# Mixture of experts on one core: expert results to separate rows for each choice, bias additions on another engine, eight chunks ahead of the experts

## The chip, the cores and the metric

One core of a Trainium2 chip runs the whole program. The metric is the device time of one execution in microseconds.

## The reference

One transformer layer on `x` of 16 batches × 512 tokens × 128 features, in float32. Attention with 16 heads of 8 features, a residual and a layer norm give x1 (8192 rows). Then a mixture of 8 experts, top 2, each with room for CAP = 320 tokens:

```python
scores, experts = jax.lax.top_k(probs, TOP_K)          # TOP_K = 2
y_fb = gelu(xf @ fw1 + fb1) @ fw2 + fb2                # fallback, all tokens
for e in range(N_EXPERTS):
    ...                                                # keep: first CAP eligible tokens
    fb_mask = fb_mask | overflow                       # no room: fallback instead
    y = jnp.where(overflow[:, None], y_fb, y)
    h = gelu(xf[idx] @ W1[e] + b1[e])
    y_e = h @ W2[e] + b2[e]
    y = y.at[idx].add(y_e * (w_e[idx] * valid)[:, None])
x = layernorm(x1 + y)
```

## The kernel before, in words

The first part (lines 40 to 759, to 846 us) is the attention, batch by batch; SP's queue feeds it (L204 to L266): weights, then for each batch the loads of `z`, single rows of maxima (L236), three copies of q and k (L216) and the stacks loaded back (L226, L227). The change adds to this queue and to Pool's prologue; nothing else of the attention changes.

The second part (`feed_forward`, L787 on) works on 16 chunks of 512 tokens, each four tiles of 128 (ST = 4). `z` holds x1 with the token on the partition.

1. TensorE transposes x1 into `x1T` and computes the router's logits (L1036 to L1060). VectorE finds first and second choices (L1305 to L1321), then for each expert the rank of each token in its queue: TensorE multiplies (`ranks`), VectorE decides who finds room (L1328 to L1355). `over` is 1 for a token without room. ScalarE's two exponentials (L1224, L1225), each side with a load of its activation table, give the scores; VectorE waits for them in step e = 2.
2. Eight one-hot products (L1367 to L1383 on VectorE, `hots` on TensorE) turn ranks into a list of tokens for each expert's slots; L1385 to L1391 make row numbers of it: `from_row` to gather, `to_row` to scatter. Then `rows_done`.
3. Beside this TensorE computes the fallback for EARLY = 6 chunks, in pieces: four first layers (`layer1`) and four second layers (`layer2`) for each chunk. RANK_AT and HOT_AT name the pieces behind which ranks and one-hot products stand. ScalarE applies gelu (L1200) and copies y out of PSUM (`keep_y`, L1206). Pool adds the bias `fb2` to each of these copies (L976), VectorE adds the result where `over` is 1 into `z` (L1397), and SP writes `z` to `sum_rows` in DRAM (L945 for the late chunks, L952 for the early ones).
4. Pool, in program order after the six bias additions: gathers of experts 0 to 5 (L983, three of each), then for each expert three scatters that add into `sum_rows` (L995), with a wait for those of the expert before (L991), and the gather six experts ahead. TensorE transposes the rows, and runs both layers of each expert (L1135, L1160, L1148); VectorE adds `b2` and weighs (L1405 to L1414, `weighed`).
5. After the experts TensorE computes the fallback of the other ten chunks (L1166 to L1174). VectorE adds bias and multiplies by `over` (`late_y`, L1420, L1421).
6. When all scatters have landed, SP loads all sixteen chunks of `sum_rows` into `z` (L956), and only after them issues the output writes (L960), each after a wait for ScalarE's and Pool's half of the chunk (`out_ready`, `out_ready2`). For each chunk VectorE adds the late y (L1426), takes statistics (L1431, L1435); Pool adds epsilon and takes the power −1/2 (`root`, L1017, L1019); VectorE makes the shift (L1441); ScalarE normalises two tiles of the chunk, Pool the other two (L1246, L1024).

The order inside an engine is its program order. VectorE: statistics of chunk k, then the shift of chunk k−1. Pool: root of chunk k, then `normalise` of chunk k−1. ScalarE, which isn't changed in this:

```python
for k in range(EARLY + 1, CHUNKS):
    gelus(place(k), S, fb1)
    keep_y(k - 1)
    if k == CHUNKS - 2:
        for j in range(EARLY // 2):
            normalise(j)
for j in range(EARLY // 2, EARLY):
    normalise(j)
keep_y(CHUNKS - 1)
for j in range(EARLY, CHUNKS):
    normalise(j)
```

Of the kernel before, what the change touches and what calls it, by code (L numbers as in the profile page):

```python
# [12 lines left out]
P = 128  # L13
# [26 lines left out]
def attention(nc, ctx, block, x_dram, wqkv_dram, wout_dram, ident, ident_dram, z, moments, rstd, attn_last, w_r, early_loads):  # L40
# [77 lines left out]
    minus_half_set = sem("minus_half_set")  # L118
    rstd_done = sem("rstd_done")
# [85 lines left out]
    def _(sp):  # L205
# [58 lines left out]
        batches(body)  # L264
        sp.wait_ge(early_in, 16 * len(early_loads))
# [3 lines left out]
    def _(pool):  # L269
# [3 lines left out]
        nc.gpsimd.memset(minus_half[:, :], -0.5).then_inc(minus_half_set, 1)  # L273
        for b in (0, 1):
            nc.gpsimd.memset(v_ones[b][:, :, :, :], 1.0).then_inc(v_ones_set, 1)
# [499 lines left out]
NV = 2  # L775
ROW = E + EXP
EARLY = 6
# [3 lines left out]
HOT_AT = [26, 28, 30, 32, 34, 36, 38, 40]  # L781
AHEAD = 6
WAITING = 4
# [3 lines left out]
def feed_forward(nc, ctx, block, w, ident, z, moments, rstd, attn_last, w_r, fw1, fb1, out_dram):  # L787
# [13 lines left out]
    sum_rows = nc.dram_tensor("sum_rows", [TOK + ET * P, E], F32, kind="Internal").ap()  # L801
# [8 lines left out]
    token_f = sb("token_f", [P, TILES, NV])  # L810
    token_b = sb("token_b", [P, TILES, NV], BF16)
# [8 lines left out]
    zero = sb("f_zero", [P, E])  # L820
# [31 lines left out]
    veps = sb("veps", [P, TILES])  # L852
    minus_half = sb("minus_half", [P, ST])
# [35 lines left out]
    fb_done = sem("fb_done")  # L889
# [9 lines left out]
    sum_ready = sem("sum_ready")  # L899
    sum_out = sem("sum_out")  # L900
    spare_out = sem("spare_out")
    weighed = sem("weighed")
    scatter_out = sem("scatter_out")
    sum_load = [sem(f"sum_load{k}") for k in range(CHUNKS)]
    stats2_done = sem("stats2_done")
    aggr2_done = sem("aggr2_done")
    veps_done = sem("veps_done")
# [11 lines left out]
    sum_view = sum_rows[0:TOK, :].rearrange("(p n) e -> p n e", n=TILES)  # L919
# [5 lines left out]

    @block.sync
    def _(sp):
        for dst, src in ((order[:, :], w["order"]), (upto_f[:, :], w["upto"]), (token_f[:, :, :], w["token_no"]),
# [11 lines left out]
        sp.wait_ge(consts, 2)  # L940
        for t in range(ET):
            sp.dma_start(sum_rows[TOK + t * P:TOK + (t + 1) * P, :], zero[:, :]).then_inc(spare_out, 16)
        for k in range(EARLY, CHUNKS):
            sp.wait_ge(x1_ready, k + 1)
            sp.dma_start(sum_view[:, tiles_of(k), :], z[:, tiles_of(k), 0:E]).then_inc(sum_out, 16)  # L945

# [3 lines left out]
        for k in range(EARLY):  # L950
            sp.wait_ge(sum_ready, k + 1)
            sp.dma_start(sum_view[:, tiles_of(k), :], z[:, tiles_of(k), 0:E]).then_inc(sum_out, 16)  # L952
# [11 lines left out]
    def _(pool):  # L964
        nc.gpsimd.memset(minus_half[:, :], -0.5).then_inc(consts, 1)
        nc.gpsimd.memset(zero[:, :], 0.0).then_inc(consts, 1)
        pool.wait_ge(consts, 2)
        pool.wait_ge(last_eps, 1)
        last = tiles_of(CHUNKS - 1)
        nc.gpsimd.tensor_tensor(rstd[:, last], moments[:, last, 1], minus_half[:, :], ALU.pow).then_inc(last_rstd, 1)  # L970

        def add_fb2(k):

            pool.wait_ge(y_rd, k + 1)
            yb = y_fb[:, tiles_of(k), :]
# [540 lines left out]
```

## Time and profile before

| | |
|---|---|
| median of 3 runs | 1078.39 us (1078.21 to 1079.88) |
| the profiled execution | 1078.82 us, span 1076.9 us |
| mean granted clock of TensorE | 0.981 |
| busy: TensorE, weight loads, VectorE, ScalarE, Pool | 93%, 36%, 79%, 68%, 29% |
| attention, feed-forward | 0 to 846 us, 846 to 1077 us |

Times are in microseconds unless marked ns. PE is TensorE's matmul, PEld its weight load, DVE is VectorE, ACT ScalarE, POOL GpSimd, SP SyncE; a q behind it is the engine's queue. A row of the view in order of time gives start, duration, engine, line, operation, output and inputs with shapes and how many instructions were merged; in brackets the idle time of the engine before them and what ended it. PEclk is the granted clock of TensorE as a share of full speed. Releasers are inferred from semaphore events.

### The profile page before, as it was taken

What the parts mean: (1) busy time and instruction counts of PE and PEld (TensorE: products, weight loads), DVE (VectorE), ACT (ScalarE), POOL (GpSimd) and SP (SyncE); (2) the same over time, 40 slices, a digit from 0 to 9 for tenths busy, and PEclk for the clock granted to TensorE, in tenths of its full rate; (3) what the DMA queues carried; (4) which work ended last, traced back from release to release, by engine and by line L of the source; (5) the groups of instructions that cost most, each with busy time, mean ns of one, the idle gap of its engine ahead of it and who ended that gap; (6) DMA issues with size and microseconds to landing.
All of it is one profiled execution on the core that took longest, in us unless ns stands there. A gap on an engine that the chain in (4) does not pass through costs nothing. (4 is left out here: it accounts for less than half of the span.)

```text
span 1076.9 us, 19194 instructions
## 1 busy us (share of the span) xinstructions
PE 999.5 (93%) x7032; PEld 387.3 (36%) x7032; DVE 850.3 (79%) x1860; ACT 736.3 (68%) x1406; POOL 307.8 (29%) x310
## 2 busy tenths in 40 slices
PE   4799999999999999999999999999999877599994
PEld 1123333332333233233333233333322445477773
DVE  3798888989898988989898989889894679612176
ACT  2057878787887878787778878787878653043446
POOL 4102132130303031230303031321001003776588
PEclk9999999999999999999999999999999999789997
DMA  3824354526244343536253443535100454222255
GB/s 129 224 60 144 56 147 96 143 75 134 97 102 133 67 136 75 154 77 153 89 110 115 84 135 66 146 91 136 16 12 2 127 176 166 70 42 28 22 157 156
DMA packets 103213, 111.76 MB, mean 104 GB/s; under 512 B 14160, under 2 KB 88144, under 8 KB 103120
## 3 DMA queue, kind: packets, MB, share of 16 engines
q1 hardware_dynamic: 98128, 103.64, 36.3%
q0 software_dynamic: 4992, 6.90, 3.5%
q8 instruction: 56, 0.92, 0.4%
q14 instruction: 37, 0.30, 0.1%
HBM read 57.61 MB, written 52.10 MB: 102 GB/s over the span
## 5 line engine op out<-in xcount | busy, mean ns | idle before, releaser
L646 DVE TENSOR_REDUCE neg_max<-max_ps 128x1 f32<-128x512 f32 x1024 | 657.0, 679 | 102.4 <-PE max_ps L405 99.6
L531 ACT ACTIVATE probs<-ring_ps 128x512 f32<-128x512 f32 x1024 | 545.9, 601 | 140.6 <-PE ring_ps L423 140.4
L405 PE MATMUL max_ps<-k_main,q_main 64*128 64x512 bf16 x1024 | 387.9, 393 | 12.4 <-DMA k_tail<-qk_rows 6.0
L423 PE MATMUL ring_ps<-q_tail,k_tail 64*128 64x512 bf16 x1024 | 316.3, 379 | 1.0 <-DMA q_tail<-max_part 0.9
L413 PE MATMUL ring_ps<-q_main,k_main 64*128 64x512 bf16 x1024 | 312.1, 382 | 1.5 <-ACT probs L531 0.6
L434 PE MATMUL pv_ps<-probs,v_ones 128*32 128x512 f32 x2048 | 272.8, 605 | 0.8 <-ACT probs L531 0.8
L413 PEld LDWEIGHTS ring_ps<-q_main,k_main 64*128 64x128 bf16 x1024 | 67.5, 94 | 273.9 <-ACT probs L531 231.0
L405 PEld LDWEIGHTS max_ps<-k_main,q_main 64*128 64x128 bf16 x1024 | 95.9, 94 | 123.6 <-DVE neg_max L646 70.5
L291 POOL CAST part<-whole 128x512 bf16<-128x512 f32 x28 | 17.0, 606 | 370.2 <-ACT whole L547 370.2
L423 PEld LDWEIGHTS ring_ps<-q_tail,k_tail 64*128 64x128 bf16 x1024 | 95.4, 95 | 11.6 <-DMA q_tail<-max_part 2.1
L303 POOL TENSOR_TENSOR rstd<-moments,attn_minus_half 128x4 f32<-128x4 f32 x15 | 15.5, 1033 | 208.3 <-DVE moments L698 208.3
L434 PEld LDWEIGHTS pv_ps<-probs,v_ones 128*32 128x32 f32 x2048 | 40.4, 108 | 88.9 <-ACT probs L531 55.4
L1079 PE MATMUL h_ps<-x1T,fw_sb 128*128 128x512 f32 x128 | 61.5, 614 | 0.7 <-ACT hidden L1200 0.7
L1200 ACT ACTIVATE hidden<-h_ps,fb_sb 128x512 f32<-128x512 f32 x64 | 43.1, 687 | 26.6 <-PE h_ps L1079 26.5
L360 PE MATMUL ring_ps<-xT,w_qkv 128*128 128x512 f32 x64 | 39.8, 707 | 7.6 <-ACT whole L547 6.3
L1093 PEld LDWEIGHTS y_ps<-fw_sb,hidden 128*128 128x128 f32 x352 | 45.1, 206 | 4.8 <-issue 4.8
L1093 PE MATMUL y_ps<-fw_sb,hidden 128*128 128x128 f32 x352 | 46.2, 291 | 0.0
L580 ACT COPY out_raw<-pv_ps 128x512 f32<-128x512 f32 x64 | 37.9, 592 | 10.7 <-PE pv_ps L434 10.6
L379 PE MATMUL ring_ps<-ident,out_raw 128*128 128x128 f32 x256 | 42.0, 286 | 0.8 <-ACT out_raw L580 0.8
L995 POOL DMA_INDIRECT sum_rows<-gathered,to_row x24 | 37.3, 1553 | 18.6 <-DMA sum_rows<-gathered,to_row 12.8
L278 POOL TENSOR_TENSOR rest<-whole,part 128x512 f32<-128x512 f32 x32 | 36.9, 1155 | 18.8 <-ACT whole L547 16.5
L976 POOL TENSOR_TENSOR y_fb<-y_fb,fb_sb 128x512 f32<-128x512 f32 x6 | 24.8, 4139 | 60.7 <-ACT y_fb L1206 60.7
(176 smaller groups left out, 900.9 us busy)
## 6 DMA issues: line engine op xcount, KB each, us to landing
qk_rows<-part SPq DMA_DIRECT2D x96, 384.0 KB, 3.3
q_main<-qk_rows SPq DMA_DIRECT2D x64, 256.0 KB
k_main<-qk_rows SPq DMA_DIRECT2D x64, 256.0 KB
x_rows<-z SPq DMA_DIRECT2D x16, 272.0 KB, 3.3
x_stage<-in_L_attn_x POOLq DMA_DIRECT2D x16, 256.0 KB, 3.5
z<-in_L_attn_x SPq DMA_DIRECT2D x16, 256.0 KB, 5.6
sum_rows<-z SPq DMA_DIRECT2D x16, 256.0 KB, 4.3
z<-sum_rows SPq DMA_DIRECT2D x16, 256.0 KB, 5.1
```

Of the source, the lines that this page charges most:

```text
L360: nc.tensor.matmul(bank, w_qkv[:, qk * E:(qk + 1) * E], xT[c][:, :], start=True, stop=True).then_inc(misc_wr, 1)
L379: last = nc.tensor.transpose(bank[:, t * P:(t + 1) * P], out_raw[g % 2][:, t * P:(t + 1) * P], ident[:, :])
L405: nc.tensor.matmul(max_ps[:, n % BANKS, :], q_main[c][rows, pair, t * P:(t + 1) * P], k_main[c][rows, pair, :], start=True, stop=True).the ...
L413: nc.tensor.matmul(exp_bank(n), k_main[c][rows_of(j % 2), 2 * g + j // 2, t * P:(t + 1) * P], q_main[c][rows_of(j % 2), 2 * g + j // 2, :] ...
L423: nc.tensor.matmul(exp_bank(n), k_tail[c][rows_of(j % 2), 2 * g + j // 2, t * P:(t + 1) * P], q_tail[c][rows_of(j % 2), 2 * g + j // 2, :] ...
L434: mm = nc.tensor.matmul(pv_ps[VW * j:VW * (j + 1), :], v_ones[v_slot][:, t, g * GROUP + j, :], probs[u % 2][:, j, :], start=(t == 0), stop ...
L531: nc.scalar.activation(probs[u % 2][:, j, :], exp_bank(n), ACT.Exp, scale=SCALE).then_inc(exp_done, 1)
L580: nc.scalar.copy(out_raw[g % 2][:, :], pv_ps[:, :]).then_inc(raw_done, 1)
L646: nc.vector.tensor_reduce(neg_max[pair // HP][:, parity_of(slot), pair % HP, t:t + 1], max_ps[:, n % BANKS, :], AX.X, ALU.max, negate=True ...
L1079: nc.tensor.matmul(h_ps[:, f, :], fw1[:, f * P:(f + 1) * P], x1T[:, k, :], start=True, stop=True).then_inc(h_wr, 1)
L1093: mm = nc.tensor.matmul(bank[:, t * P:(t + 1) * P], hidden[place(k) % 2][:, f, t * P:(t + 1) * P], fw2[:, f, :], start=(f == 0), stop=(f = ...
L1200: nc.scalar.activation(hidden[at % 2][:, f, 0:width], h_ps[:, f, 0:width], ACT.Gelu, bias=bias[:, f:f + 1]).then_inc(h_rd, 1)
```

## The change

- `sum_rows` gets two rows for each token, one for its first choice and one for its second, and a spare row for each unused slot. The attention's SP queue zeroes them, 512 KB in each batch. An expert's result is written to the row of its choice, without accumulation and without the wait for the scatters before. Row numbers: the second choice counts tokens from TILES on (`second`, `dest`).
- EARLY goes from 6 to 8, HOT_AT to every third piece.
- The bias additions leave Pool: VectorE adds `fb2` to early chunks and, times `over`, straight into `z` for late ones; ScalarE multiplies late y by `over` in four activations.
- The writes of `z` to `sum_rows` go. SP loads for each chunk the rows of both choices into a ring of four in `x1T`, two loads for each chunk, and issues the output writes between the loads. VectorE adds both to `z` (`add_choices`).
- Epsilon moves from Pool to VectorE. Statistics, root and shift are done for two chunks together (ROOTS: seven pairs, then two single chunks).
- The exponentials stand before the first `keep_y`, VectorE's wait for them in step e = 3.

```diff
@@ attention, SP @@
             rows(b, c, 1)
+            if b == 0:
+                sp.wait_ge(zero_set, 1)
+            each = 2 * TILES // BATCH
+            sp.dma_start(choice_rows[:, b * each:(b + 1) * each, :], zero[:, :].unsqueeze(1).to_broadcast([P, each, E])
+                         ).then_inc(choice_zeroed, 16)
             if b < BATCH - 2:
                 parts_to_dram(b + 2, c)
@@ constants @@
-EARLY = 6
+EARLY = 8
-HOT_AT = [26, 28, 30, 32, 34, 36, 38, 40]
+HOT_AT = [26, 29, 32, 35, 38, 41, 44, 47]
+SINGLE = 2
+PAIRED = (CHUNKS - SINGLE) // 2
+ROOTS = [(2 * j, 2 * j + 2) for j in range(PAIRED)] + [(k, k + 1) for k in range(2 * PAIRED, CHUNKS)]
+RING_LOADS = 4
@@ feed_forward @@
+    def loaded(k, c):
+        return x1T[:, 2 * (k % RING_LOADS) + c, :].rearrange("p (t e) -> p t e", t=ST)
@@ SP @@
-        for k in range(CHUNKS):
-            sp.dma_start(z[:, tiles_of(k), 0:E], sum_view[:, tiles_of(k), :]).then_inc(sum_load[k], 16)
-        for k in range(CHUNKS):
-            sp.wait_ge(out_ready, k + 1)
-            sp.wait_ge(out_ready2, k + 1)
-            sp.dma_start(out_view[k], result[:, tiles_of(k), :]).then_inc(out_out, 16)
+        for k in range(CHUNKS + RING_LOADS):
+            if k < CHUNKS:
+                if k >= RING_LOADS:
+                    sp.wait_ge(sums_added, k - RING_LOADS + 1)
+                for c in range(2):
+                    sp.dma_start(loaded(k, c), choice_view[c, :, tiles_of(k), :]).then_inc(sum_load[k % RING_LOADS], 16)
+            if k >= RING_LOADS:
+                n = k - RING_LOADS
+                sp.wait_ge(out_ready, n + 1)
+                sp.wait_ge(out_ready2, n + 1)
+                sp.dma_start(out_view[n], result[:, tiles_of(n), :]).then_inc(out_out, 16)
@@ Pool @@
-            if e > 0:
-                pool.wait_ge(scatter_out, 16 * ET * e)
...
-                                        compute_op=ALU.add).then_inc(scatter_out, 16)
-        for k in range(EARLY):
-            add_fb2(k)
+                                        in_=gathered[0:n, s, 0:E], in_offset=None).then_inc(scatter_out, 16)
+        def root(j):
+            first, end = ROOTS[j]
+            ts = slice(first * ST, end * ST)
+            pool.wait_ge(aggr2_done, j + 1)
+            nc.gpsimd.tensor_tensor(rstd[:, ts], moments[:, ts, 1], minus_half[:, 0:(end - first) * ST], ALU.pow).then_inc(rstd2_done, 1)
+        for j in range(len(ROOTS)):
+            root(j)
+            if j > 0:
+                for k in range(*ROOTS[j - 1]):
+                    normalise(k, j - 1)
+        normalise(CHUNKS - 1, len(ROOTS) - 1)
@@ ScalarE, keep_y @@
+            act.wait_ge(over_done, 1)
+            for t in range(ST):
+                tile = k * ST + t
+                ins = nc.scalar.activation(y_fb[:, tile, :], y_e[(k - EARLY) % 2][:, t * P:(t + 1) * P], ACT.Identity,
+                                           scale=over[:, tile:tile + 1])
@@ VectorE, before the experts @@
         for k in range(EARLY):
-            dve.wait_ge(fb_done, k + 1)
...
+            dve.wait_ge(y_rd, k + 1)
+            yb = y_fb[:, tiles_of(k), :]
+            step(vec.tensor_tensor(yb, yb, fb2[:, :].unsqueeze(1).to_broadcast([P, ST, E]), ALU.add))
+            add_over(k, lambda tile: y_fb[:, tile, :])
+        for k in range(EARLY, CHUNKS):
+            ins = add_over(k, lambda tile: fb2[:, :])
+        step(ins)
@@ VectorE, the tail @@
+        def add_choices(k):
+            dve.wait_ge(sum_load[k % RING_LOADS], 32 * (k // RING_LOADS + 1))
+            zb = z[:, tiles_of(k), 0:E]
+            step(vec.tensor_tensor(zb, zb, loaded(k, 0), ALU.add))
+            vec.tensor_tensor(zb, zb, loaded(k, 1), ALU.add).then_inc(sums_added, 1)
+            dve.wait_ge(sums_added, k + 1)
+            if k >= EARLY:
+                dve.wait_ge(y_rd, k + 1)
+                step(vec.tensor_tensor(zb, zb, y_fb[:, tiles_of(k), :], ALU.add))
+        def statistics(first, end):
+            for k in range(first, end):
+                add_choices(k)
+                for tile in range(k * ST, (k + 1) * ST):
+                    ins = vec.bn_stats(stats2[:, tile, :], z[:, tile, 0:E])
+            step(ins)
+            for tile in range(first * ST, end * ST):
+                ins = vec.bn_aggr(moments[:, tile, :], stats2[:, tile, :])
+            step(ins)
+            ts = slice(first * ST, end * ST)
+            vec.tensor_scalar(moments[:, ts, 1], moments[:, ts, 1], EPS, None, ALU.add).then_inc(aggr2_done, 1)
+        for j, (first, end) in enumerate(ROOTS):
+            statistics(first, end)
+            if j > 0:
+                scale_and_shift(j - 1)
+        scale_and_shift(len(ROOTS) - 1)
```

`add_over` is VectorE's former L1396 to L1398 for one chunk, with the addend as an argument.

## Rows read from the trace of the kernel before

**Rows 1.** Stages in the view by stretches (PE, PEld, DVE, ACT, POOL busy; PEclk).

```profile
900.00:932.00 32.00, 23.14 (x220) 19.31 (x217) 30.91 (x43) 4.61 (x7) 17.67 (x2) 0.84 0.40 149
...
932.00:952.00 20.00, 9.14 (x33) 5.87 (x32) 3.15 (x12) 5.49 (x12) 14.72 (x15) 0.66 0.38 99
```

**Rows 2.** Waits of SP's queue, 1015 to 1077 us (total, times, longest).

```profile
SPq L960 <- ACT y_fb L1246: 28.0, 15, 17.8
```

**Rows 3.** The sixteen output writes of L960: duration min/median/max in ns.

```profile
L960 SPq DMA_DIRECT2D out<-y_fb x16: 372/372/435, 1052.9 to 1072.8; - x16
```

**Rows 4.** DVE in order of time, 848 to 932 us.

```profile
877.73 0.69 DVE L1336 TENSOR_REDUCE r<-logits 128x64 f32<-128x512 f32 x1 [4.07 <-ACT r L1225]
...
926.72 1.24 DVE L1386 SCALAR_TENSOR_TENSOR row_f<-found 128x24 f32<-128x24 f32 x1
...
927.99 0.18 DVE L1387 TENSOR_SCALAR from_f<-row_f 128x24 f32<-128x24 f32 x1
...
928.68 3.50 DVE L1397 SCALAR_TENSOR_TENSOR z<-y_fb,r,z 128x128 f32<-128x128 f32 x13
```

**Rows 5.** The eight products of L1378: duration min/median/max in ns.

```profile
L1378 DVE TENSOR_TENSOR one_hi<-is_hi,token_b x8: 946/950/2017, 897.4 to 924.6; 128x768 bf16<-128x768 bf16 x8
```

**Rows 6.** POOL around the first gathers, in order of time.

```profile
933.15 1.98 POOL L976 TENSOR_TENSOR y_fb<-y_fb,fb_sb 128x512 f32<-128x512 f32 x1 [5.24 <-ACT y_fb L1206]
...
935.30 1.17 POOL L983 DMA_INDIRECT gathered<-x_rows,from_row  x1 [0.17 <-issue]
...
938.06 0.92 POOL L983 DMA_INDIRECT gathered<-x_rows,from_row  x1 [0.30 <-issue]
```

**Rows 7.** PE: first expert's transposes, second layers of experts 0 and 1.

```profile
940.62 0.96 PE L1135 MATMUL tr_ps<-ident,gathered 128*128 128x128 f32 x3 [8.16 <-DMA gathered<-x_rows,from_row]
...
951.75 2.96 PE L1148 MATMUL y_ps<-w_sb,hidden 128*128 128x128 f32 x24
...
957.47 2.97 PE L1148 MATMUL rank_ps<-w_sb,hidden 128*128 128x128 f32 x24
```

**Rows 8.** The 24 scatters of L995: duration min/median/max in ns.

```profile
L995 POOL DMA_INDIRECT sum_rows<-gathered,to_row x24: 1425/1566/1919, 957.9 to 1019.6; - x24
```

**Rows 9.** ACT: copies of chunks 12 and 13, first normalisations.

```profile
1044.53 0.59 ACT L1206 COPY y_fb<-y_ps 128x512 f32<-128x512 f32 x1 [2.88 <-PE y_ps L1093]
...
1051.54 0.59 ACT L1206 COPY y_fb<-rank_ps 128x512 f32<-128x512 f32 x1 [2.88 <-PE rank_ps L1093]
...
1052.02 2.42 ACT L1246 ACTIVATE y_fb<-z,shift,rstd 128x128 f32<-128x128 f32 x6
```

**Rows 10.** The sixteen loads of L956: duration min/median/max, then landing.

```profile
L956 SPq DMA_DIRECT2D z<-sum_rows x16: 359/752/1059, 1022.6 to 1034.2; - x16
...
DMA to landing us min/median/max: 3.0/5.1/5.5
```

**Rows 11.** DVE on one late chunk, 1047 to 1051 us.

```profile
1047.34 0.68 DVE L1420 TENSOR_TENSOR y_fb<-y_fb,fb_sb 128x512 f32<-128x512 f32 x1
...
1049.64 0.87 DVE L1431 BATCH_NORM_STATS2 stats<-z 128x6 f32<-128x128 f32 x4
...
1050.55 0.38 DVE L1435 BATCH_NORM_AGGREGATE moments<-stats 128x2 f32<-128x6 f32 x4
```

**Rows 12.** POOL in the tail: one normalisation, then its last chunk.

```profile
1047.22 1.85 POOL L1024 TENSOR_SCALAR y_fb<-z,rstd,shift 128x128 f32<-128x128 f32 x2
...
1069.61 0.23 POOL L1017 TENSOR_SCALAR veps<-moments 128x4 f32<-128x4 f32 x1
...
1069.92 1.04 POOL L1019 TENSOR_TENSOR rstd<-veps,minus_half 128x4 f32<-128x4 f32 x1
...
1070.96 1.73 POOL L1024 TENSOR_SCALAR y_fb<-z,rstd,shift 128x128 f32<-128x128 f32 x4
```

**Rows 13.** SP's queue in one batch of the attention.

```profile
128.14 3.71 SPq L236 DMA_DIRECT2D q_tail<-max_part  x6
...
134.91 8.77 SPq L216 DMA_DIRECT2D qk_rows<-part  x6
```

More of the change, by code:

```diff
@@ L37, with attention @@
 EPS = 1e-5
[L40 removed]
+def attention(nc, ctx, block, x_dram, wqkv_dram, wout_dram, ident, ident_dram, z, moments, rstd, attn_last, w_r, early_loads, choice_rows, zero):
     def sb(name, shape, dt):
@@ L273, in _ @@
         nc.gpsimd.memset(minus_half[:, :], -0.5).then_inc(minus_half_set, 1)
+        nc.gpsimd.memset(zero[:, :], 0.0).then_inc(zero_set, 1)
         for b in (0, 1):
@@ L965, in _ @@
         nc.gpsimd.memset(minus_half[:, :], -0.5).then_inc(consts, 1)
-        nc.gpsimd.memset(zero[:, :], 0.0).then_inc(consts, 1)
-        pool.wait_ge(consts, 2)
+        pool.wait_ge(consts, 1)
         pool.wait_ge(last_eps, 1)
         last = tiles_of(CHUNKS - 1)
[L970 to L975, printed above, removed]
-            nc.gpsimd.tensor_tensor(yb, yb, fb2[:, :].unsqueeze(1).to_broadcast([P, ST, E]), ALU.add
-                                    ).then_inc(fb_done, 1)
+        nc.gpsimd.tensor_tensor(rstd[:, last], moments[:, last, 1], minus_half[:, 0:ST], ALU.pow).then_inc(last_rstd, 1)
         def gather(e):
@@ L1026, in normalise @@
             last.then_inc(out_ready2, 1)
-        for k in range(CHUNKS):
-            root(k)
-            if k > 0:
-                normalise(k - 1)
-        normalise(CHUNKS - 1)
+        for j in range(len(ROOTS)):
[4 more added lines that the diff above has]
+        normalise(CHUNKS - 1, len(ROOTS) - 1)
     @block.tensor
@@ L1219, in _ @@
             gelus(k, S, fb1)
-            keep_y(k - 1)
             if k == 1:
@@ L1240, in _ @@
             gelus(EARLY + e, CAP, b1[:, e, :])
+        root_of = [j for j, (first, end) in enumerate(ROOTS) for _ in range(first, end)]
         def normalise(k):
-            act.wait_ge(shift2_done, k + 1)
+            act.wait_ge(shift2_done, root_of[k] + 1)
             for tile in range(k * ST, k * ST + NORM_TILES):
@@ L1354, in _ @@
         slots_of(EXP - 1)
-        step(vec.tensor_scalar(over[:, :], free[:, :], -1.0, 1.0, ALU.mult, ALU.add))
+        vec.tensor_scalar(over[:, :], free[:, :], -1.0, 1.0, ALU.mult, ALU.add).then_inc(over_done, 1)
+        dve.wait_ge(over_done, 1)
         vec.tensor_reduce(slot_c[:, 0, :], slot_of[:, :, :], AX.X, ALU.max)
@@ new lines, in _ @@
+        vec.scalar_tensor_tensor(dest[:, :], found[:, 1, :], float(2 * TILES), found[:, 0, :], ALU.mult, ALU.add)
+        vec.scalar_tensor_tensor(row_f[:, :], found[:, 1, :], float(TILES), found[:, 0, :], ALU.mult, ALU.add)
+        step(vec.tensor_scalar(second[:, :], found[:, 0, :], float(TILES), float(-TILES), ALU.is_gt, ALU.mult))
+        vec.scalar_tensor_tensor(to_f[:, :], dest[:, :], -1.0, miss[:, :], ALU.add, ALU.add)
+        step(vec.scalar_tensor_tensor(from_f[:, :], row_f[:, :], -1.0, second[:, :], ALU.add, ALU.add))
@@ L1390, in _, with add_over @@
+        step(vec.tensor_scalar(from_f[:, :], from_f[:, :], 0.0, None, ALU.max))
         vec.tensor_copy(from_row[:, :], from_f[:, :])
         vec.tensor_copy(to_row[:, :], to_f[:, :]).then_inc(rows_done, 1)
+        def add_over(k, addend):
+            for tile in range(k * ST, (k + 1) * ST):
+                ins = vec.scalar_tensor_tensor(z[:, tile, 0:E], addend(tile), over[:, tile:tile + 1], z[:, tile, 0:E],
+                                               ALU.mult, ALU.add)
+            return ins
@@ L1393, in _ @@
+        dve.wait_ge(ld_fb, N_FB)
         dve.wait_ge(x1_out, 16 * CHUNKS)
         for k in range(EARLY):
-            dve.wait_ge(fb_done, k + 1)
-            for tile in range(k * ST, (k + 1) * ST):
-                ins = vec.scalar_tensor_tensor(z[:, tile, 0:E], y_fb[:, tile, :], over[:, tile:tile + 1], z[:, tile, 0:E],
-                                               ALU.mult, ALU.add)
-            ins.then_inc(sum_ready, 1)
+            dve.wait_ge(y_rd, k + 1)
+            yb = y_fb[:, tiles_of(k), :]
+            step(vec.tensor_tensor(yb, yb, fb2[:, :].unsqueeze(1).to_broadcast([P, ST, E]), ALU.add))
+            add_over(k, lambda tile: y_fb[:, tile, :])
```

127 lines of the change are left out of this document (41 added, 86 removed).

## The prediction, made before the change was run

> **What bounds the kernel now.** I read the page first. TensorE is busy for 93% of the span there, but that is an average over the attention, where nothing that matters here changes, and the feed-forward part after 846 us, where everything does. So I went on to the view by stretches. From 900 to 932 us the granted clock is 0.84 of full speed, from 932 to 952 only 0.66, and there TensorE works 9.14 of 20 us [rows 1]: it waits for the experts' rows. Its first expert transposes start at 940.62, after 8.16 us of idle time that a gather ended [rows 7]. The gathers are late for a reason that the order in time shows: VectorE has the row numbers ready when it starts L1397 at 928.68 [rows 4], but Pool's queue still holds the last bias addition (933.15, 1.98 us), and the first gather starts at 935.30 [rows 6]. After the experts TensorE runs without gaps to about 1062 us, and then come 15 us of normalising and writing. The third thing to see is SP's queue: its first output write waited 17.8 us for ScalarE's first normalisation [rows 2], which stands in ScalarE's program behind the copy of chunk 13 (1051.54, then L1246 at 1052.02) [rows 9]. In this kernel that wait is harmless, since all loads were issued before it, between 1022.6 and 1034.2 [rows 10].
>
> The profiled execution took 1078.82 us, 1.92 more than its span of 1076.9; the median of the runs is 1078.39. I make the sum in the span's own time and add 1.9. About 0.2% (2.2 us) is what a measurement of this kernel can tell from no change.
>
> **The front, which gets faster.** VectorE waits 4.07 us for ScalarE's exponentials [rows 4]. They now run before the first copy of y, and the step that needs them comes one expert later; rank products on TensorE take a little of it back (gaps of some 0.35 us), so I take −3.7. The slowest one_hi product took 2.02 us instead of 0.95 [rows 5] beside a Pool addition that is gone: −1.1. L1386 took 1.24 us, beside another Pool addition, and L1387, of the same size, 0.18 [rows 4]: −1.05. Three small steps are added to the row numbers: +0.35. So they are ready 5.5 us earlier, at 923.2, and Pool, with nothing ahead of the gathers, starts them at 923.4 and not at 935.3. From the first gather to the third are 2.76 us [rows 6], from there to the transposes 2.56 [rows 6, 7]: expert 0 is there at 928.7.
>
> TensorE gets there later than that. Its last one-hot product comes before 926.7 [rows 4], now about 921; behind it stand one first layer and two second layers of a chunk, one and a half chunks of 7.01 us (the distance of two copies) [rows 9]: 921 + 10.6 = 931.6. The experts start then, 9.0 us earlier. From the first transposes to the second layer of expert 0 it took 11.13 us, with a wait and at a reduced clock [rows 1, 7]; at full clock an expert takes 5.72 [rows 7], and with two more transposes and a copy I take 7.4: 939.0 instead of 951.75, −12.7.
>
> Two things could take some of that back. VectorE's bias additions now lie beside the gathers: 64 at 3.50/13 = 0.27 us [rows 4] and 8 of 0.7 [rows 11], 23 us in all. The row shows little: the gather that ran beside L1397 took 1.17 us, its undisturbed neighbour 0.92 [rows 6]; for the nine gathers that come first in line 0 to 2.2 us, and I take 0.7, as only part of them lies beside. The Trainium skill says more, in "SBUF — State Buffer", section "SBUF: two separate sides": VectorE and GpSimd share a pair of ports under an exclusive lock, and an operation of VectorE that holds it blocks GpSimd altogether, so that descriptors of Pool's transfers are not written. By that rule the gathers would wait out 23 us of additions and the run would end near 1126 us; the row's quarter speaks against it, the measurement decides. Second, scatters 0 and 1 stand ahead of gathers 6 and 7 on Pool. A scatter took 1.57 us [rows 8]; without accumulation it is between that and a gather's 0.95; gather 7 would be 0 to 4 us late, I take 0. VectorE's additions end near 946 and hold up expert 0's result (y at 942), but only scatter 0 needs that. So the experts come 12.0 us earlier.
>
> After the experts there are eight chunks instead of ten: −14.0. The copy of chunk 13 then starts at 1051.54 − 12.0 − 14.0 = 1025.5. It is now four activations; six take 2.42 us [rows 9], so 1.6. TensorE ends near 1036, 26 us earlier than before. Scatters no longer wait for each other and end between 990 and 1005, well before that.
>
> **The tail, which gets slower.** Here lies the decision. SP now issues, in one order: loads of chunk k (two for each chunk), then the output write of chunk k−4, then loads of k+1. A write holds the loads behind it. The loads of chunk 5 stand behind the write of chunk 0, and that waits for ScalarE's first normalisation, as before [rows 2]. So only chunks 0 to 4 can be summed early, and the tail starts at 1025.5 + 1.6 + 0.8 = 1027.9.
>
> It then goes round a ring. VectorE does statistics in pairs, and shift j−1 comes after the statistics of pair j. The pair (2j, 2j+1) needs loads 2j+1, behind write 2j−4, which needs shift j−2 and Pool's normalisation of chunk 2j−4, which stands behind root j−1, which needs the statistics of pair j−1. So no two pairs overlap. One round, after the statistics of a pair:
> - Pool's power of eight columns: not in the trace. Four take 1.04, a cheap operation of the same size 0.23 [rows 12]; if only the rest doubles, 1.85. Bounds 1.04 (nothing doubles) to 2.08. I take 1.85.
> - Pool's two tiles of the old chunk: 1.73 for four [rows 12], 0.88; beside additions of VectorE up to 1.85 [rows 12].
> - The write's issue, 0.37 [rows 3], two load issues (0.36 to 1.06 each) and landing, 3.0 to 5.1 [rows 10]: 3.7 to 7.6. Both ends belong to other conditions, one load on empty queues and sixteen in a row; two loads behind a write are nearer the first, so 4.7.
> - VectorE: two additions of 0.72, statistics 0.9, aggregates of two chunks 0.8, the new epsilon step 0.2 [rows 11]: 3.35. From chunk 8 on a third addition, 0.72.
> - Three semaphores: 0.2.
>
> That is 11.0 us, and 11.7 from chunk 8 on. The first half round (write, loads, VectorE: 8.0) ends at 1035.9 for pair (4, 5). Then 1046.9, 1058.6, 1070.3, 1082.0 for pair (12, 13). Chunk 15, behind write 10, comes alone: 1.85 + 0.88 + 4.7 + 0.1 + 3.7 = 11.2, 1093.2. After it: power 1.04, shift 0.2, two chunks on Pool 1.75, and 4.2 from Pool's last instruction to the end of the span (1072.7 to 1076.9) [rows 12], together 7.3 with semaphores: 1100.5, with 1.9 **1102 us**.
>
> All low ends together (round 9.2, tail start 1.5 earlier) give 1091; all high ends (round 14, start 6 later) about 1130.
>
> **Free edits.** Sixteen writes of zeros, 512 KB each, stand in SP's queue after L236; in a batch SP has issued L236 at 131.85 and waits until 134.91 for L216 [rows 13], so the writes fill a gap of 3 us. If that cover is gone, the writes of L216 and the loads after them slip by up to 3 us; below zero nothing is possible, as no work leaves the attention. I take 0. The zeroed writes and loads that leave SP in the feed-forward part, the larger constant table and the zero row's memset wait for nobody. Scatters without order gain nothing at the end: loads 5 on wait for ScalarE anyhow.
>
> **Rivals.**
> - **The ring does not bind** (faster). Place: write 0 ahead of loads 5. If loads ran ahead of the writes, VectorE would keep pace behind TensorE, which ends at 1036: copy 1.6, one addition, statistics and aggregates 2.0, power, shift and normalising 3.0, end 4.2, some 1048, with 1.9 about **1050 us**. It decides where a round takes under 6.3 us: there 1102 − 5 × (11.0 − 6.3) is the time before. For it: no engine is full in the tail. Against: the waiting write of [rows 2], and 9.2 as the lowest sum of a round. Chance 0.08.
> - **The early start is not reached**: gathers or scatter 0 starved by VectorE, or idle time at a reduced clock as in [rows 1]. Then only the 14.0 remain, and the tail starts 12 us later: **1114 us**. For it: the 1.17 of [rows 6]. Against: its size. Chance 0.12.
> - **The zeros collide** with the attention's loads; half a microsecond for each batch gives 1102 + 8 = **1110 us**. Against: the empty gap of [rows 13]. Chance 0.04.
> - The change does what it says as far as rows and order go; that unordered scatters shorten anything is what I doubt.
>
> **How the numbers follow.** Forecast 0.76, with 1091 to 1118 as its own range. The predicted time is that of the forecast. The range reaches from 1088 to 1119: it takes in the two slower rivals and leaves out the faster one and the extremes. Faster 0.08, within 0.2% 0.02 (a round near 6.3), slower 0.90.
>
> **What would show it.** Right: in the changed trace the first gather starts near 923 and the experts near 932; TensorE ends near 1036 and 60 us of tail follow, in which VectorE, Pool, ScalarE and SP each stand idle for most of the time; VectorE waits for a load, SP for Pool, Pool for VectorE, in rounds near 11 us for a pair; loads of chunk 5 are issued right after the first write. Wrong: loads of chunk 5 issued before ScalarE's first normalisation, or writes going out in quick succession.

## The result and the profile after

The changed kernel takes 1108.51 us (median of 4, 1108.04 to 1109.17) against 1078.30 (1077.30 to 1079.88) for the kernel before, a ratio of 1.0279 [1.0261, 1.0297]: slower by 30.2 us. The forecast of 1102 lies 6.5 below it, the range holds it. The profiled execution took 1108.04 us, its span 1105.8, 2.2 less.

The view by stretches of the changed kernel, with the columns of [rows 1] (busy time of PE, PEld, DVE, ACT, POOL; PEclk; DMA share; GB/s):

```profile
900.00:932.00 32.00, 29.77 (x260) 22.26 (x258) 30.98 (x55) 10.59 (x16) 8.14 (x6) 1.00 0.28 100
932.00:952.00 20.00, 13.08 (x60) 9.06 (x59) 13.89 (x50) 7.47 (x15) 16.65 (x12) 0.92 0.14 29
...
981.00:1040.00 59.00, 58.44 (x336) 42.36 (x334) 16.51 (x61) 27.59 (x57) 14.30 (x15) 1.00 0.25 79
1040.00:1106.00 66.00, 6.28 (x32) 6.08 (x32) 34.70 (x136) 15.98 (x40) 24.07 (x35) 0.56 0.43 129
```

Two things answer to [rows 1]. From 900 to 932 us TensorE is busy for 29.77 us instead of 23.14, at the full clock instead of 0.84: the front has become faster. VectorE no longer waits for the exponentials (4.07 us before [rows 4]), the slowest of the eight one_hi products takes 0.95 us instead of 2.02 [rows 5], and the small step of 1.24 us [rows 4] takes 0.18. And the last line is new: for 66 us no engine is busy for much more than half of the time, and TensorE for a tenth. The attention ends at 846 us as before, so the loss lies in this tail.

The order in time of SP's queue in the tail shows the order that it was given, loads of two chunks ahead and then write by write:

```profile
996.50 5.89 SPq L962 DMA_DIRECT2D x1T<-sum_rows  x10
1034.40 0.39 SPq L967 DMA_DIRECT2D out<-y_fb  x1
1034.83 1.00 SPq L962 DMA_DIRECT2D x1T<-sum_rows  x2
...
1044.57 0.39 SPq L967 DMA_DIRECT2D out<-y_fb  x1
1045.00 0.99 SPq L962 DMA_DIRECT2D x1T<-sum_rows  x2
...
1055.34 0.39 SPq L967 DMA_DIRECT2D out<-y_fb  x1
```

The loads of chunks 0 to 4 go out at 996.50. Those of chunk 5 go out at 1034.83, right behind the first write, which waited since 1002 for a normalisation. VectorE and Pool then go round with SP. First VectorE's first sum of the pairs (4, 5) to (8, 9), with the idle time before it in brackets, then Pool's roots:

```profile
1038.70 0.69 DVE L1431 TENSOR_TENSOR z<-z,x1T 128x512 f32<-128x512 f32 x1 [24.09 <-DMA x1T<-sum_rows]
...
1049.02 0.69 DVE L1431 TENSOR_TENSOR z<-z,x1T 128x512 f32<-128x512 f32 x1 [4.37 <-DMA x1T<-sum_rows]
...
1060.20 0.69 DVE L1431 TENSOR_TENSOR z<-z,x1T 128x512 f32<-128x512 f32 x1 [4.95 <-DMA x1T<-sum_rows]
```

```profile
1041.99 1.64 POOL L1008 TENSOR_TENSOR rstd<-moments,minus_half 128x8 f32<-128x8 f32 x1 [25.68 <-DVE moments L1448]
...
1052.31 2.09 POOL L1008 TENSOR_TENSOR rstd<-moments,minus_half 128x8 f32<-128x8 f32 x1 [6.96 <-DVE moments L1448]
...
1064.21 2.08 POOL L1008 TENSOR_TENSOR rstd<-moments,minus_half 128x8 f32<-128x8 f32 x1 [8.08 <-DVE moments L1448]
...
1075.76 2.08 POOL L1008 TENSOR_TENSOR rstd<-moments,minus_half 128x8 f32<-128x8 f32 x1 [7.74 <-DVE moments L1448]
```

From root to root are 10.32, 11.90 and 11.55 us: the ring, with 11.0 and 11.7 forecast. Who waited for whom from 1000 to 1106 us, in the waits of SP and of VectorE (total, times, longest):

```profile
SPq L966 <- POOL y_fb L1013: 61.7, 10, 13.1
...
SPq L967 <- ACT y_fb L1245: 19.3, 3, 18.9
```

```profile
DVE z L1431 <- DMA x1T<-sum_rows: 56.8, 9, 24.1
```

[Rows 2] had SP's long wait for ScalarE too, 17.8 us, with nothing behind it that anybody needed. Now loads stand behind it, and VectorE stands idle for 56.8 us until loads land.

The other place to see is Pool's queue in the front, against [rows 6], and beside it VectorE's last block of additions:

```profile
922.34 1.25 POOL L982 DMA_INDIRECT gathered<-x_rows,from_row  x1 [72.85 <-DVE to_row L1393]
...
934.43 1.45 POOL L982 DMA_INDIRECT gathered<-x_rows,from_row  x1 [0.30 <-issue]
936.19 0.91 POOL L982 DMA_INDIRECT gathered<-x_rows,from_row  x1 [0.31 <-issue]
937.40 0.99 POOL L982 DMA_INDIRECT gathered<-x_rows,from_row  x1 [0.30 <-issue]
938.70 6.77 POOL L982 DMA_INDIRECT gathered<-x_rows,from_row  x1 [0.31 <-issue]
945.78 0.91 POOL L982 DMA_INDIRECT gathered<-x_rows,from_row  x1 [0.30 <-issue]
```

```profile
936.16 8.49 DVE L1397 SCALAR_TENSOR_TENSOR z<-fb_sb,r,z 128x128 f32<-128x128 f32 x32
944.69 0.42 DVE L1416 TENSOR_TENSOR gathered<-y_ps,b_sb 128x256 f32<-128x256 f32 x1
```

The first gather starts 13 us earlier than before; 11.9 were forecast. But eight of them take 1.25 to 1.52 us instead of 0.92, and the eleventh, issued while VectorE runs 32 additions in one go, takes 6.77 and ends 0.8 us after that block. TensorE waits for it, and its clock falls:

```profile
932.00 0.58 PE L1125 MATMUL tr_ps<-ident,gathered 128*128 128x128 f32 x3
...
941.51 2.97 PE L1138 MATMUL y_ps<-w_sb,hidden 128*128 128x128 f32 x24
948.28 0.69 PE L1125 MATMUL logit_ps<-ident,gathered 128*128 128x128 f32 x3 [3.81 <-DMA gathered<-x_rows,from_row]
948.90 4.01 PE L1150 MATMUL h_ps<-gatheredT,w_sb 128*128 128x320 f32 x8
952.76 2.96 PE L1138 MATMUL rank_ps<-w_sb,hidden 128*128 128x128 f32 x24
```

The second layers of experts 0 and 1 start at 941.51 and 952.76, 11.25 us apart instead of the 5.72 of [rows 7]. Behind the idle time L1150 takes 4.01 us where its neighbours take 2.42, at a mean granted clock of 0.92 in this stretch.

### The profile page after: what moved, and what is told of

The parts are those of the page before. It is cut to its first block and busy times, and to the rows that moved or that the text cites. A ratio compares the mean times of both kernels' runs of the same rounds, so it can differ in the third digit from the quotient of the medians.

```text
span 1105.8 us, 19251 instructions
## 1 busy us (share of the span) xinstructions
PE 998.1 (90%) x7032; PEld 385.7 (35%) x7032; DVE 869.3 (79%) x1923; ACT 740.7 (67%) x1430; POOL 263.8 (24%) x281
## 5 line engine op out<-in xcount | busy, mean ns | idle before, releaser
L1431 DVE TENSOR_TENSOR z<-z,x1T 128x512 f32<-128x512 f32 x16 | 11.0, 688 | 56.8 <-DMA x1T<-sum_rows 56.8
L982 POOL DMA_INDIRECT gathered<-x_rows,from_row x24 | 32.3, 1347 | 79.9 <-DVE to_row L1393 72.9
L1245 ACT ACTIVATE y_fb<-z,shift,rstd 128x128 f32<-128x128 f32 x32 | 13.3, 485 | 49.9 <-DVE shift L1453 49.9
```

Of the source, the lines that this page charges most:

```text
L982: pool.indirect_dma_start(out=gathered[0:n, s, :], out_offset=None, in_=x1_rows, in_offset=bass.IndirectOffsetOnAxis(ap=from_row[0:n, s:s ...
```

## The experiments

Each ran beside the kernel before on one chip, and its ratio is to that; but not all ran on the same chip. The kernel before took 1079.56 us beside the first four, 1079.83 beside the next four and 1078.75 beside the last three, against 1078.30 beside the changed kernel. So a difference in us between runs of two groups carries up to 1.5 us that no edit made. The feed-forward part, too, starts at another time in each profiled execution, from 845.3 to 848.1 us. The expectations call the gather that is shut out the twelfth; in order of time it is the eleventh. Where an edit changes the number of lines, later lines carry a number one to three off. Before the first four, the theory was: write 0 ahead of loads 5 costs most; statistics in pairs lengthen the ring; the additions beside the gathers cost some microseconds; the unordered scatters bring nothing.

**Loads first.** SP issues all loads as the ring's sums free it, then the writes.

```diff
-        for k in range(CHUNKS + RING_LOADS):
-            if k < CHUNKS:
+        for k in range(CHUNKS):
...
-            if k >= RING_LOADS:
-                n = k - RING_LOADS
+        for n in range(CHUNKS):
```

> The order on SP alone is undone: all loads are issued first (each still waits for its place in the ring of four), the sixteen output writes after them. Nothing else changes. Theory (a write holds the loads behind it): the rounds vanish, TensorE still ends near 1043, and the tail behind it is about as long as before the change, 14 us; 1057 us (1052 to 1064). Rival (the tail is long because of what it holds: two loads, wider powers, a third addition, each dear in itself): 1085 or more. Rival (ScalarE's late start of normalising alone sets the end): no change within 5 us of 1108.

Measured: 1060.15 us (1059.15 to 1060.73), 0.9807 [0.9786, 0.9829]. This one order costs the change 48.4 us; with it put right, the change is a gain of 1.9%. VectorE in the tail, by lines, from 1000 to 1053 us (busy, mean ns, idle before):

```profile
L1430 DVE TENSOR_TENSOR z<-z,x1T 128x512 f32<-128x512 f32 x16 | 11.6, 728 | 0.6
L1429 DVE TENSOR_TENSOR z<-z,x1T 128x512 f32<-128x512 f32 x16 | 10.9, 682 | 8.6 <-DMA x1T<-sum_rows 8.6
```

The waits for loads shrink from 56.8 us in nine waits to 8.6 in one, the wait for the first load. In this stretch VectorE is busy for 49.09 of 53 us, TensorE for 43.42: now VectorE's own work bounds the tail.

**Statistics chunk by chunk**, the write order as in the change.

```diff
-SINGLE = 2
+SINGLE = CHUNKS
```

> Statistics, root and shift for each chunk alone instead of for pairs; SP's order with its ring stays. Theory: a load then stands behind the write of a chunk whose shift is four chunks old, so rounds of about 10.4 us overlap four deep and VectorE's own work, 3.9 us for a late chunk and 3.1 for an early one, sets the pace: 1089 us (1083 to 1096). Rival (the ring is slow whatever the grouping, since SP holds the loads until ScalarE starts): 1105 or more. Rival (more powers on Pool cost more than they free): above 1108.

Measured: 1087.43 us (1084.62 to 1088.99), 1.0059 [1.0041, 1.0077]. Pool's late roots now start 3.64 us apart:

```profile
1056.87 1.45 POOL L1008 TENSOR_TENSOR rstd<-moments,minus_half 128x4 f32<-128x4 f32 x1 [0.86 <-DVE moments L1448]
1060.52 1.45 POOL L1008 TENSOR_TENSOR rstd<-moments,minus_half 128x4 f32<-128x4 f32 x1 [0.86 <-DVE moments L1448]
1064.16 1.45 POOL L1008 TENSOR_TENSOR rstd<-moments,minus_half 128x4 f32<-128x4 f32 x1 [0.86 <-DVE moments L1448]
```

Two chunks take 7.28 us instead of a round of 11.55 to 11.90. With single chunks the ring is four stages deep, and once it runs, VectorE is its bound and not the transfer: from 1030 us on it waits for loads only twice, 25.2 us in all, of which 23.8 are the wait for the loads behind the first write. So it takes both, the write ahead of the loads and the pairs, to make the long rounds; the late start of the tail (first write at 1034.68) remains in this run, which still is no faster than the kernel before. (Single chunks with the loads first were not run.)

**The 32 additions behind the experts**, the rest as in the change.

```diff
-        for k in range(EARLY, CHUNKS):
-            ins = add_over(k, lambda tile: fb2[:, :])
-        step(ins)
...
             ins.then_inc(weighed, 1)
+        for k in range(EARLY, CHUNKS):
+            ins = add_over(k, lambda tile: fb2[:, :])
+        step(ins)
```

> The 32 additions of the bias into the late chunks of z go on VectorE from ahead of the experts to behind them. Theory (they hold up the twelfth gather, 6.77 us instead of 1.4, which keeps TensorE waiting 3.8 us and then runs expert 2 at a low clock): the experts end 5 us earlier, and as the tail starts from there, 1103.5 us (1102 to 1105). Rival (the gather is held by its own queue): 1108.5 within 1.

Measured: 1104.35 us (1102.47 to 1105.32), 1.0215 [1.0190, 1.0240], 4.2 less than the change. The gathers from the ninth to the eighteenth take 0.90 to 0.95 us, and the transposes of the fourth expert's rows (945.99) wait for nothing. The shut-out gather is real, and so is its price. In Pool's queue something else stands behind the experts; it matters in a later run:

```profile
987.89 8.97 POOL L992 DMA_INDIRECT sum_rows<-gathered,to_row  x1 [2.98 <-DVE gathered L1420]
997.17 0.97 POOL L992 DMA_INDIRECT sum_rows<-gathered,to_row  x1 [0.30 <-issue]
```

**The scatters in order again.**

```diff
             pool.wait_ge(weighed, e + 1)
+            if e > 0:
+                pool.wait_ge(scatter_out, 16 * ET * e)
```

> The wait of a scatter for those of the expert before is put back; the scatters still write plainly to separate rows. Theory (in this kernel nothing at the end waits for the scatters, since the tail starts with ScalarE's first normalisation): 1108.5 within 1.5. Rival (free order is a gain that the tail hides in part): 1111 or more, by 1.8 us for each of several scatters that wait for a landing.

Measured: 1109.41 us (1108.61 to 1110.57), 1.0267 [1.0243, 1.0290]. The last scatter is issued at 1001.62 instead of 994.37 and the loads begin at 1003.74, and the end does not move: what the change says it does with the order works, and it buys nothing while chunk 5 waits for ScalarE. (Whether it buys something with the loads first wasn't tried.)

**Normalisations earlier on ScalarE.** It does those of chunks 0 and 1 behind the copy of chunk 11 and of 2 and 3 behind that of 13.

```diff
+            if k == CHUNKS - 4:
+                normalise(0)
+                normalise(1)
             if k == CHUNKS - 2:
-                for j in range(EARLY // 2):
-                    normalise(j)
+                normalise(2)
+                normalise(3)
```

> SP's order stays; on ScalarE the normalisations of chunks 0 and 1 go behind the copy of chunk 11, those of 2 and 3 stay behind that of 13. Theory (the start and the rounds add up: pair (4, 5) comes 14 us earlier, but write 2 still waits for the copy of chunk 13, so one round is saved): 10.3 us less than the changed kernel, 1098 us (1095 to 1101). Rival (the start alone moves the end): 14 us less, 1094.5. Rival (only the rounds count, the start is covered by them): 1108.5 within 1.5.

Measured: 1096.89 us (1095.85 to 1099.77), 1.0154 [1.0133, 1.0176], 11.6 less than the change. The two groups of runs differ by 1.5 us, so the number alone does not part the theory's 10.3 from the rival's 14; the order in time does. The first write goes out at 1022.68 instead of 1034.40, and the root of pair (4, 5) starts 11.4 us earlier (1030.62), but that of pair (6, 7) only 7.7 (1044.58), as write 2 waits for the normalisations behind the copy of chunk 13; the last root starts 8.1 us earlier. That copy comes 2.3 us later in this execution than in the changed kernel's (1034.77), so the edit is worth some 10.4 us there: the start counts, less one round, as the theory has it.

**A pause after every four of the 32 additions**, ahead of the experts as in the change.

```diff
         for k in range(EARLY, CHUNKS):
-            ins = add_over(k, lambda tile: fb2[:, :])
-        step(ins)
+            step(add_over(k, lambda tile: fb2[:, :]))
```

> The 32 additions stay ahead of the experts, with a wait of VectorE for itself behind every four. Theory (a gather gets its turn in the pauses of VectorE; 32 additions without one shut it out): the twelfth gather takes about 1.5 us and the time is that of the version with the additions behind the experts, 1104.5 us (1103 to 1106). Rival (additions shut gathers out however they are spaced): 1108.5 within 1.

Measured: 1103.63 us (1100.94 to 1105.09), 1.0225 [1.0201, 1.0248], 4.9 less than the change, for seven waits more. VectorE does the same additions in the same place; no gather from the ninth on takes more than 1.06 us, and that one is the eleventh:

```profile
937.18 1.06 POOL L982 DMA_INDIRECT gathered<-x_rows,from_row  x1 [0.30 <-issue]
```

The copy of chunk 13 starts 110.1 us after the first gather in the changed kernel, 104.5 here and 104.6 with the additions behind the experts: the shut-out gather costs 5.6 us up to there. So it is not the additions that shut a gather out but their coming without a pause.

**Loads first and the additions behind the experts**, the two edits above together.

> Loads first, and the 32 bias additions behind the experts. Theory (the experts end 4 us earlier, scatters and loads with them, and the tail is of the same length): 1056 us (1054 to 1058). Rival (the additions now stand ahead of VectorE's tail, which bounds it): 1060 or more.

Measured: 1063.59 us (1063.33 to 1065.17), 0.9853 [0.9831, 0.9875]. A miss: 7.6 above the forecast and 3.4 above the loads-first run alone. The rival named there (the additions stand ahead of VectorE's tail and lengthen it) gave the right time. But the order in time of Pool and SP shows another cause:

```profile
987.37 8.97 POOL L990 DMA_INDIRECT sum_rows<-gathered,to_row  x1 [2.97 <-DVE gathered L1418]
996.65 0.97 POOL L990 DMA_INDIRECT sum_rows<-gathered,to_row  x1 [0.30 <-issue]
```

```profile
1000.07 37.91 SPq L961 DMA_DIRECT2D x1T<-sum_rows  x32
```

VectorE's block runs from 987.02 to 995.50 and then waits 8.05 us for the first load. It was not in VectorE's way; it shut out the first scatter of the last expert, and the loads, which wait for all scatters, began at 1000.07 instead of 996.92, as much later as the run took longer. The third experiment had the same scatter (8.97), without a price as its tail waited for ScalarE.

**Six chunks ahead instead of eight**, with loads first; the loads of chunk 3 then wait for a first layer that reads the same buffer.

```diff
-EARLY = 8
+EARLY = 6
-HOT_AT = [26, 29, 32, 35, 38, 41, 44, 47]
+HOT_AT = [26, 28, 30, 32, 34, 36, 38, 40]
...
+            elif 2 * k >= EARLY:
+                sp.wait_ge(h_wr, FC * (place(2 * k + 1) + 1))
```

> Loads first, and six chunks ahead of the experts instead of eight, with the one-hot products at the pieces of before; SP's loads of chunk 3 wait for the first layer of chunk 7, whose place they take. Theory (the two chunks filled a wait for gathers that stays empty now, so they come back behind the experts): TensorE ends 14 us later and the time is 1073 us (1069 to 1076). Rival (the gathers gate the experts anyway and TensorE has slack behind them): 1060 within 3.

Measured: 1076.60 us (1074.67 to 1078.70), 0.9967 [0.9956, 0.9979], 0.6 above the expected band. With six chunks ahead the loads-first kernel takes 16.4 us more and is within 0.3% of the kernel before. From 932 to 952 us TensorE again works only 9.26 of 20 us, at a granted clock of 0.59, much as in [rows 1], but not for the same reason. The edit makes VectorE's block one of 40 additions, as ten chunks are late now (934.90 to 945.48); the ninth gather, issued at 937.42, takes 8.84 us and ends 0.8 us behind the block, and TensorE waits 6.56 us for these rows. TensorE ends at 1063.6 instead of 1043.4, 20.2 us later and not 14; 1.9 of these are a later first gather (924.62 against 922.75). How much of the 16.4 us belongs to the two chunks and how much to the longer block, no run separates.

To settle the miss, three runs, all with loads first, differ only in where the 32 additions stand and whether they pause. **Spread:** two chunks of additions behind the weighting of each of the first four experts.

```diff
             ins.then_inc(weighed, 1)
+            for k in range(EARLY + 2 * e, min(EARLY + 2 * e + 2, CHUNKS)):
+                step(add_over(k, lambda tile: fb2[:, :]))
```

> All 22 free loads ahead of the writes, as in the run with loads first (1060.15 us), and the 32 additions of the fallback's second bias no longer in one block: two chunks of them behind the weighting of each of the first four experts, where VectorE has idled 3.8 to 5.1 us per expert. Theory (the 32 additions without a pause cost by keeping Pool's gathers and scatters out, wherever they stand, 6.77 us of a gather ahead of the experts and 8.97 us of a scatter behind them): the loads begin about 992 instead of 996.9, and 1055.5 us (1053.5 to 1057.5). Rival (the run with loads first and the additions behind the experts lost its 3.4 us because of something else, such as where TensorE's last chunks come, not by the scatter kept waiting): 1060 or more.

Measured: 1055.88 us (1053.94 to 1057.45), 0.9778 [0.9759, 0.9797]. No transfer is shut out any more (the longest, beside the additions, takes 1.75 us), and the loads begin 3.5 us earlier than in the loads-first run (996.92):

```profile
993.43 38.40 SPq L961 DMA_DIRECT2D x1T<-sum_rows  x32
```

**Behind the experts, with pauses:** the run that missed, with one difference.

```diff
         for k in range(EARLY, CHUNKS):
-            ins = add_over(k, lambda tile: fb2[:, :])
-        step(ins)
+            step(add_over(k, lambda tile: fb2[:, :]))
```

> The run with loads first and the additions behind the experts (1063.59 us), its one difference a semaphore wait after every four of the 32 additions. They still stand ahead of VectorE's tail and still take some 9 us. Theory (a scatter that got in only when the additions had ended cost that run its time: 8.97 us instead of 0.97): the last scatters take up to 1.5 us each, the loads begin about 994 instead of 1000.07, and 1057.5 us (1056 to 1059.5). Rival (the additions cost as VectorE's own work ahead of a tail that VectorE bounds): 1063.5, no change.

Measured: 1055.55 us (1055.19 to 1056.23), 0.9780 [0.9763, 0.9796], 8.0 less than without pauses, a little better than expected. Pool and SP at the same place:

```profile
987.04 1.63 POOL L990 DMA_INDIRECT sum_rows<-gathered,to_row  x1 [2.98 <-DVE gathered L1418]
988.98 0.97 POOL L990 DMA_INDIRECT sum_rows<-gathered,to_row  x1 [0.31 <-issue]
```

```profile
992.38 38.04 SPq L961 DMA_DIRECT2D x1T<-sum_rows  x32
```

The scatter takes 1.63 us instead of 8.97, and the loads begin 7.7 us earlier. VectorE's block takes 9.37 us instead of 8.48, and its tail begins right behind it (996.09). The same work of VectorE in the same place now costs 8.0 us less, so the rival does not account for the miss. That the additions, now directly ahead of the tail, still cost a little is open.

**Ahead of the experts, with pauses.** The edit is that of the sixth experiment.

> Loads first (1060.15 us) and the additions where the change has them, ahead of the experts, with a wait after every four. Theory (no gather waits 6.77 us, so experts, scatters, loads and TensorE's last chunks all come some 5 to 7 us earlier and VectorE's gap-free tail with them): 1055 us (1053 to 1057). Rival (with the loads first the tail is bound by something that does not move with the experts): 1059 to 1061.

Measured: 1053.74 us (1052.78 to 1055.65), 0.9770 [0.9752, 0.9787], the lowest median, 25.0 us below the kernel before on its chip and 54.8 below the change; the intervals of the last three runs overlap, so which place for the additions is best isn't shown.

```profile
989.42 37.69 SPq L961 DMA_DIRECT2D x1T<-sum_rows  x32
```

Against the loads-first run (996.92, 1060.15 us) loads and end move together in all three: loads 3.5, 4.5 and 7.5 us earlier, the median 4.3, 4.6 and 6.4, the span of the profiled execution itself 3.1, 4.4 and 7.8. Part of this was there before the additions: the first gather starts at 922.75 in the loads-first run and at 924.41, 921.50 and 920.75 in these.

## Why the prediction was right, and where it was off

| step | forecast | measured |
|---|---|---|
| row numbers ready, first gather | 923.2, 923.4 | 922.05, 922.34 |
| first expert transposes | 931.6 | 932.00 |
| second layer of expert 0 | 939.0 | 941.51 |
| gathers slowed by additions, whole effect | 0.7 | 8.6 |
| copy of chunk 13 starts | 1025.5 | 1032.47 |
| first write | 1027.9 | 1034.40 |
| statistics of pair (4, 5) done | 1035.9 | 1041.9 |
| rounds | 11.0, then 11.7 | 10.3, then 11.9, 11.6, 11.8 |
| statistics of pair (12, 13) done | 1082.0 | 1087.4 |
| statistics of chunk 15 done | 1093.2 | 1098.8 |
| end of the span | 1100.5 | 1105.8 |

**The structure held**, in both directions. The front became faster by the steps named, TensorE was handed two chunks less after the experts, and all of it was lost to one order: write 0 ahead of loads 5, with the pairs making the rounds long. The loads-first run shows the order as a cause, the early normalisations show the start of the tail, and the run without pairs shows the rounds. The rival "the ring does not bind" put 1050 on what would be if loads ran ahead of the writes; the run that makes them do so gave 1060.15, with the shut-out gather's price still in it, and 1053.74 without it. What bounds the tail there is not what the rival had, VectorE keeping pace behind TensorE, but VectorE's own work (busy for 49.09 of 53 us in the loads-first run).

**The step that failed in size** is one term of the front: "I take 0.7, as only part of them lies beside". From row to row: the first eight gathers, slowed, made TensorE wait 1.27 and 1.84 us, and the gather of 6.77 put 11.25 us in place of 5.72 between the experts 0 and 1, 5.5 more, together 8.6. The start was 0.4 late, and the way to expert 0's second layer, without its waits, took 6.4 and not 7.4. So 8.6 + 0.4 − 1.0, less the 0.7 that were in the sum, is 7.3, against 7.0 by which the copy of chunk 13 was late. Two runs without the shut-out gather bear out its part, 5.6.

The forecast took its bound from a misread row. The gather of 1.17 us (935.30 [rows 6]) did not run beside the additions shown in [rows 4], which go on to 934.01 (20 in all) and were over by then. It ran beside the last four, which VectorE did by themselves after a wait:

```profile
935.16 1.14 DVE L1397 SCALAR_TENSOR_TENSOR z<-y_fb,r,z 128x128 f32<-128x128 f32 x4 [1.15 <-POOL y_fb L976]
```

So 0.25 us was the price of a block of four, and the first eight gathers of the changed kernel, beside such blocks with one wider addition ahead of each, paid 0.33 to 0.60. What a long series does stood in the trace before as well: [rows 1] has Pool busy for 17.67 us with two bias additions, and one of the six took 16.44 us where the shortest took 1.26:

```profile
L976 POOL TENSOR_TENSOR y_fb<-y_fb,fb_sb x6: 1262/1625/16437, 875.8 to 933.2; 128x512 f32<-128x512 f32 x6
```

It began at 910.25, in the middle of VectorE's one-hot products, which have no idle time from 894.76 to 925.56, and ended 1.1 us after them. That is the picture of the gather of 6.77; that one cause makes both isn't shown. At the start of the block of 32 two gathers took only 0.91 and 0.99; the third was kept out. The chance of 0.12 for "the early start is not reached" priced all of it away (1114); the truth was a little over half of that.

The Trainium skill's page "SBUF — State Buffer", section "SBUF: two separate sides", had been weighed there: an exclusive lock on a shared pair of ports. That page of the Trainium skill has the lock held for one instruction and, for an operation with two SBUF inputs such as these additions, only against a GpSimd operation that reads SBUF; that the gathers would wait out all 23 us (some 1126 us by it, an estimate) was the forecast's own extension. The traces agree that Pool can be kept out altogether, but for a whole block and not for one instruction of 0.27 us: gathers waited for its end for 6.77 us (32 additions) and 8.84 (40), a scatter for 8.97 (32). They do not bear out the 23 us: the additions of the early chunks, between which VectorE waits, let gathers through at 1.25 to 1.52 us, and a pause after every four brought the gather of 6.77 to 1.06 and the scatter of 8.97 to 1.63. That it is the lock that keeps Pool out isn't shown by any run; that the block without a pause does, and pauses end it, is.

**Terms that offset.** Four activations of the late copy took 1.14 us, not 1.6. The power of eight columns took 2.08 in most rounds, the high bound and not 1.85, but 1.64 in the first, where VectorE's next addition began 0.33 us behind the root's start (1042.32) and not 0.10 ahead of it as in the second; four columns take 1.01 where VectorE idles and 1.45 beside its additions (in the run without pairs). So what was added to the estimate is at least in part company and not columns. Write, loads and landing took 4.30 us the first time and 4.45 to 4.86 in the rounds against 4.7, VectorE's part 3.20 against 3.35. From the copy of chunk 13 to the end of the span were 73.3 us against 75.0, so the tail made good 1.7 of the 7.0 that the front was late. (The high end of a round, put at 14, is 15.1 with the 1.85 us that the forecast's list allows for Pool's tiles; nothing rested on it.) TensorE ended at 1052.3 and not at 1036: gelu of chunk 15 stands behind ScalarE's normalisations in its program, and in the ring those wait 6.88 us for a shift. VectorE asks for that chunk's y only at 1096.57, so it cost nothing.

**Edits costed at nothing** were free: the attention ends at 846 us with the zero writes in it, and the scatters, 0.97 us each without accumulation instead of 1.57 [rows 8], gain nothing in the changed kernel, with order or without.

## What to carry to other kernels

In a queue that issues in order, ask of each waiting transfer what stands behind it: a write that waits for the end of a chain must not stand ahead of the loads that start the chain, however short its own issue. Where several stages form a ring, count how many items fit into it at a time; pairing items to save instructions can leave one in flight, and then latencies add up that had been hidden. And where one engine issues indirect transfers beside another's long series of small instructions, look at the longest of those transfers, not at their mean: here a wait after every four additions, for nothing else than the pause, was worth 5 to 8 us. The trace of the kernel before had one long operation of that kind already, a Pool addition of 16.44 us.

## What the runs showed that had not been expected

- A series of additions on VectorE without a wait kept one indirect transfer of Pool out until its end: 32 of them (8.49 us) a gather for 6.77 us (0.92 undisturbed) and a scatter for 8.97 (0.97), 40 of them (10.58 us) a gather for 8.84. Two gathers issued 0.03 and 1.24 us into the block of 32 went through (0.91, 0.99), a scatter issued 0.35 us into one did not; why is open. With a wait after every four additions the gather took 1.06 us and the scatter 1.63, and where the fours were spread over the experts no transfer took more than 1.75.
- A scatter that doesn't accumulate holds Pool for 0.97 us, one that does for 1.57 (medians of 24; the rows they write differ too). The order alone is not the reason: with the wait put back a scatter takes 0.97.
- Pool's power takes longer beside VectorE's additions: for 4 columns 1.01 us where VectorE idles, 1.45 beside it; for 8 columns 1.64 and 2.08.
